# Edge pairs of half a group, two per trip, in the message sums of a two-layer graph kernel

## Chip, cores, metric

One core of one Trainium2 chip runs the whole program in one launch. The metric is the device time of one execution in microseconds (us).

## What is computed

Two layers run over 3125 nodes with 256 features and 50000 edges, sorted by target. Each layer adds a graph part and a linear attention to its input and sends the sum through a mixture of experts. What matters here is the graph part, a sum over edges:

```python
# layer 0: msg = top-32 of each row of feat @ W_neigh
summed = segment_sum(msg[src], dst, num_segments=n)
deg    = segment_sum(ones, dst, num_segments=n)
out    = feat @ W_self + summed / maximum(deg, 1)[:, None]
# layer 1: rows of x scaled by 1/sqrt(deg), summed over the edges, then @ W.T
```

Targets are skewed (`3125 * u ** 2`), so low node numbers have many edges. The attention of both layers has 8 heads with elu(q)+1 and elu(k)+1. Layer 0 follows it with two layer norms and a GELU network.

## The kernel before, in words

**Groups and pairs.** Nodes stand in 25 tiles of 128 rows (NT), handled as 5 chunks of 5 tiles (NC, CT). Edges stand in 49 groups (NG) of 1024, and a group is 8 columns of 128 edges (GT). A *pair* is a group and a target tile that it has edges for. The sum of a pair is 8 matrix products: a one-hot matrix (128 edges by 128 targets) times the gathered rows (128 edges by 257, the last column all ones for the degree). Each product in 32 bits is two MATMUL instructions in the trace.

**Gather.** GpSimd (POOL) fetches the rows of a group with 8 indirect DMAs (line 526) into one of 7 places of `ring` (R), and before it reuses a place it waits in `freed` until TensorE (PE) has used the group that was there. `landed` counts groups that have arrived. It is raised for a group once the next one has been issued.

**Pair loop.** `segment` stands once on VectorE (DVE, lines 962 to 979) and once on PE (lines 1495 to 1510). Both run a hardware loop whose bounds come from `seg_row` and whose trips are pairs. A trip of DVE reads a word of `pair_row` into registers (line 968), from which come the group, the tile of this pair and the tile of the pair before. It builds 4 one-hots into the first half of `oh` and 4 into the second (line 975), each half behind a wait until PE has used that half two halves ago (`half_used`, line 973). Then it adds the sum of the *pair before* from PSUM into `acc` (line 979). Two PSUM banks (6 and 7) take turns by pair. `half_used` begins at 2, so the first two halves don't wait. A trip of PE waits for `landed`, and before each half for `oh_half`.

```python
for h in range(2):
    v.wait_ge(S["half_used"], (n + n0) * 2 + (h + 1))
    for j in range(GH * h, GH * (h + 1)): ...            # 4 one-hots, line 975
v.wait_ge(S["added"], n + n0 + (1 + L))
v.tensor_tensor(r, r, ps[...pair before...], ALU.add)    # line 979
```

**Order of the work.** The trips are cut into 35 segments, laid by hand between the steps of the attention. In layer 0 each chunk has seven, called 0 to 6 here. On DVE segment 0 stands ahead of the queries (line 1093), 1 ahead of the division by the denominators (line 1101), 2 inside the first layer norm between its statistics (line 1114) and its scales (line 1118), 3 ahead of its multiplication (line 1125), 4 and 5 ahead of the second sum (line 1134), 6 inside the second layer norm. On PE segments 1 to 3 stand together ahead of the transposes of line 1391, 5 and 6 together behind the product of line 1593. ScalarE (ACT) normalizes with the scales (lines 728 and 740). In layer 1 a first loop over the chunks has three segments and a second loop has four: 0 ahead of the queries (line 1093), 1 ahead of line 1144 (then the reciprocal of line 1145, 8 us), 2 ahead of the addition of line 1155, 3 behind it. The last segment of either layer holds all groups from 34 on: in layer 0 it is segment 6 of the last chunk, so the end of the second layer norm comes after it on DVE. Behind the loop DVE adds the last pair (line 1166) and raises `agg_done`, on which the expert part of the layer rests.

**Lists.** Early in layer 0, `borders`, `steps`, `columns` and `words` (lines 917 to 958) build `pair_row` and `seg_row` on the chip from the lowest and highest target of each group: products of a step matrix (49 partitions by 1227) with columns, two products for each 512 columns (lines 1474 and 1475), then DVE operations on one partition. POOL's gather of group 3 waits for the finished list.

Of the kernel before, what the change touches and what calls it, by code (L numbers as in the profile page):

```python
# [12 lines left out]
P = 128  # L13
N = 3125
D = 256
# [17 lines left out]
MAXN = NG * NT + 2  # L33
# [54 lines left out]
def build(nc, a, out):  # L88
    ctx = ExitStack()
    with ctx:  # L90
# [20 lines left out]
        step = ring[0:NG, 3 * SLOT:3 * SLOT + MAXN]  # L111
        src = sb("src", [P, ET], I32)
        dst = sb("dst", [P, DW])
        pair_row = sb("pair_row", [1, MAXN], I32)
        g_row = ring[0:1, 3 * SLOT + MAXN:3 * SLOT + 2 * MAXN]
        w_row = ring[0:1, 3 * SLOT + 2 * MAXN:3 * SLOT + 3 * MAXN + 1]
        bi_row = sb("bi_row", [1, NG], I32)
        seg_row = sb("seg_row", [1, NC * PARTS + 1], I32)
        dg = ring[0:NG, SLOT:SLOT + GE].bitcast(I32)
        dn = ring[0:NG, SLOT + GE:SLOT + 2 * GE].bitcast(I32)  # L120
# [6 lines left out]
        sm = sb("sm", [NG, 12])  # L127
        smi = sb("smi", [NG, 3], I32)
# [173 lines left out]
        G_AT = (0, 2 * B, 7 * B)  # L302
        W_AT = (B, 6 * B, 7 * B + D)
# [159 lines left out]
        def _(gp):  # L463
# [26 lines left out]
            for L in range(2):  # L490
# [8 lines left out]
                if L == 1:  # L499

                    ntot = gp.value_load(bi_row[0:1, NG - 1:NG], min_val=1, max_val=MAXN)
                    off = gp.snap(ntot * 2 + 2)
# [337 lines left out]
        def _(v):  # L840
# [76 lines left out]
            def borders():  # L917
# [9 lines left out]
                do(v.scalar_tensor_tensor(delta, ln, -1.0, hi, ALU.add, ALU.subtract))  # L927
                v.sem_inc(S["pairs_prepared"], 1)

            def steps():  # L930
                v.wait_ge(S["pairs_summed"], 1)
                do(v.tensor_copy(bi, ps[0:NG, 7 * B + D:7 * B + D + 1]))
                do(v.tensor_copy(bi_row[:], ps[0:1, 7 * B + D + 4:7 * B + D + 4 + NG]))
# [5 lines left out]
                ch.link(v.memset(w_row[:, 0:1], NT))  # L939
                do(v.tensor_scalar(step, iota[0:NG, 0:MAXN], bi, None, ALU.is_ge))  # L940
                v.sem_inc(S["pairs_prepared"], 1)

            def columns():
                for k, q in enumerate(range(0, MAXN, 512)):
                    m = min(512, MAXN - q)
                    v.wait_ge(S["pairs_summed"], 2 + k)
                    ch.link(v.tensor_scalar(g_row[0:1, q:q + m], ps[0:1, G_AT[k]:G_AT[k] + m], float(NG - 1), None, ALU.min))
                    do(v.scalar_tensor_tensor(w_row[0:1, 1 + q:1 + q + m], ps[0:1, W_AT[k]:W_AT[k] + m], lo0[0:1, 0:1], iota[0:1, q:q + m], ALU.add, ALU.add))
                    v.sem_inc(S["pairs_listed"], 1)

            def words():
                do(v.scalar_tensor_tensor(g_row, g_row, float(1 << 5), w_row[:, 1:MAXN + 1], ALU.mult, ALU.add))
                do(v.tensor_scalar(g_row, g_row, float(1 << 7), None, ALU.mult))
                do(v.scalar_tensor_tensor(pair_row[:], w_row[:, 0:MAXN], float(1 << 19), g_row, ALU.mult, ALU.add))
# [7 lines left out]
            def segment(L, at, n0, k0, k1):  # L962

                s0 = v.value_load(seg_row[0:1, bass.ds(at, 1)], min_val=0, max_val=MAXN) if k0 == 0 else reached[0]
                s1 = v.value_load(seg_row[0:1, bass.ds(at + k1, 1)], min_val=1, max_val=MAXN)
                reached[0] = s1
                with v.Fori(s0, s1) as n:
                    pr = v.value_load(pair_row[0:1, bass.ds(n, 1)], min_val=0, max_val=((NT + 1) << 19) - 1)
                    g4 = v.snap(pr // (1 << 12) % 128 * GT, min_val=0, max_val=(NG - 1) * GT)
                    w128 = v.snap(pr % 4096, min_val=0, max_val=NT * P)  # L970
                    wp = v.snap(pr // (1 << 19) * AP_, min_val=0, max_val=NT * AP_)
                    for h in range(2):
                        v.wait_ge(S["half_used"], (n + n0) * 2 + (h + 1))
                        for j in range(GH * h, GH * (h + 1)):
                            i = v.tensor_scalar(oh[:, j, :], iota[:, bass.ds(w128, P)], dst[:, bass.ds(g4 + j, 1)], None, ALU.is_equal)  # L975
                        i.then_inc(S["oh_half"], 1)
                    v.wait_ge(S["added"], n + n0 + (1 + L))
                    r = acc[:, bass.ds(wp, AP_)]
                    v.tensor_tensor(r, r, ps[:, bass.ds(((n + n0 + 1) % 2) * B + 6 * B, AP_)], ALU.add).then_inc(S["added"], 1)  # L979

            for L in range(2):
# [90 lines left out]
                else:  # L1072
                    v.wait_ge(S["sums_begun"], 16 * (NC + 1))
                    n0 = v.snap(v.value_load(bi_row[0:1, NG - 1:NG], min_val=NG, max_val=MAXN))
# [305 lines left out]
        def _(pe):  # L1380
# [86 lines left out]
            mm(ps[0:NG, 7 * B + D:7 * B + D + 1], tri[0:NG, 0:NG], cnt, start=True, stop=True)  # L1467
            mm(ps[0:1, 7 * B + D + 4:7 * B + D + 4 + NG], cnt, tri[0:NG, 0:NG], start=True, stop=True).then_inc(S["pairs_summed"], 1)
# [26 lines left out]
            def segment(L, at, n0, k0, k1):  # L1495

                s0 = pe.value_load(seg_row[0:1, bass.ds(at, 1)], min_val=0, max_val=MAXN) if k0 == 0 else reached[0]
                s1 = pe.value_load(seg_row[0:1, bass.ds(at + k1, 1)], min_val=1, max_val=MAXN)
                reached[0] = s1
                with pe.Fori(s0, s1) as n:  # L1500
                    pr = pe.value_load(pair_row[0:1, bass.ds(n, 1)], min_val=0, max_val=((NT + 1) << 19) - 1)
                    g = pe.snap(pr // (1 << 12) % 128, min_val=0, max_val=NG - 1)
                    pe.wait_ge(S["landed"], g + (NG * L + 1))
                    pe.sem_inc(S["idle_t"], 1)
# [261 lines left out]
```

## Time and profile before

| what | value |
|---|---|
| median of 3 runs | 1738.41 us (1738.12 to 1739.19) |
| the profiled execution, own time | 1739.52 us |
| its span, first to last instruction | 1737.8 us |
| mean granted clock of PE, share of full | 0.865 |
| busy: PE, DVE, POOL, ACT | 76%, 50%, 53%, 22% |
| layer 0, first to last pair product | 167.7 to 631.1 us |
| layer 1, last pair product ends | 1371.5 us |

The span begins with the dense parts of layer 0 and the lists (to about 165 us), then come attention and pairs of layer 0 (to 640 us), routing and experts (to 850), the same for layer 1 (pairs to 1372 us) and its experts (to the end). Busy shares are averages over these stages. The trace shows the program's instructions with their start, their duration and what ended the idle time ahead of them. "issue" is time for which it shows no cause, here mostly register work of the sequencer, whose instructions are listed by line as DVEq or PEldq.

### The profile page before, as it was taken

How to read it: one execution, taken by the hardware profiler on the slowest of the kernel's cores; microseconds unless marked ns; L12 is line 12 of the kernel's file. 1: busy time of each engine (PE TensorE's matmuls, PEld its weight loads, DVE VectorE, ACT ScalarE, POOL GpSimd, SP SyncE). 2: the span in 40 equal slices, each digit the busy share in tenths (PEclk: the TensorE clock that was granted, in tenths of full speed). 3: DMA queues.
4: the chain of work that ended last, by engine and by line, in shares of the span. 5: the costliest groups of instructions: out<-in, count | busy, mean ns of one | idle time of the engine just before them, and what ended most of it. 6: DMA issues, size and time to landing. Idle time of an engine off the chain costs nothing.

```text
span 1737.8 us, 24537 instructions
## 1 busy us (share of the span) xinstructions
PE 1327.1 (76%) x5630; PEld 1030.1 (59%) x5631; DVE 873.9 (50%) x2988; ACT 388.3 (22%) x634; POOL 914.0 (53%) x954
## 2 busy tenths in 40 slices
PE   4778788887879957068278887777799881599996
PEld 3656666676767747057245655655577681366674
DVE  7974555555655566348532336665665442031314
ACT  3522223121220013057132110000000140233321
POOL 3127777777777710526677777777767103101111
PEclk8988989999999985579579898888899985799998
DMA  8614343343343310189364443444333104333410
GB/s 306 244 57 118 105 118 107 116 118 105 103 125 114 105 31 1 67 247 326 115 207 119 120 134 119 120 118 118 100 93 103 31 1 169 111 116 98 132 67 23
DMA packets 102917, 205.29 MB, mean 118 GB/s; under 512 B 20931, under 2 KB 64380, under 8 KB 101833
## 3 DMA queue, kind: packets, MB, share of 16 engines
q0 software_dynamic: 46048, 118.34, 23.1%
q1 hardware_dynamic: 56808, 86.27, 14.7%
q8 instruction: 22, 0.36, 0.1%
q14 instruction: 39, 0.31, 0.1%
HBM read 164.28 MB, written 50.09 MB: 123 GB/s over the span
## 4 chain that ended last, share of the span: by engine, by line
PE 36%; DVE 6%; issue 3%; ACT 2%; DMA 1%; POOL 1%; SPq 1%; DVEq 1%; POOLq 0%; ACTq 0%
PE ps L1508 13%; PE ps L1703 6%; PE ps L1692 6%; DVE TE L1145 2%; PE ps L1490 2%; PE ps L1397 2%; PE ps L1605 2%; PE ps L1619 1%; POOL slots L548 1%; PE ps L1391 1%; SPq L394 1%; DMA acc<-both 1%; PE ps L1518 1%; DVE X L1187 1%; PE ps L1639 1%
## 5 line engine op out<-in xcount | busy, mean ns | idle before, releaser
L1508 PE MATMUL ps<-ring,oh 128*128 x2336 | 576.7, 403 | 84.9 <-DVE oh L975 80.0
L1508 PEld LDWEIGHTS ps<-ring,oh 128*128 128x128 f32 x2336 | 460.3, 201 | 196.1 <-issue 126.2
L526 POOL DMA_INDIRECT ring<-both,src x392 | 376.6, 961 | 127.5 <-issue 118.8
L526 POOL DMA_INDIRECT ring<-table,src x392 | 377.2, 962 | 118.4 <-issue 116.1
L975 DVE TENSOR_SCALAR oh<-iota,dst 128x128 f32 x1168 | 261.0, 312 | 333.8 <-PE ps L1508 244.4
L548 POOL DMA_INDIRECT slots<-X,sidx x50 | 50.2, 1003 | 202.4 <-DVEq L1285 98.5
L567 POOL DMA_INDIRECT out_dram<-Wk,oidx x32 | 31.4, 982 | 209.6 <-DVEq L1345 188.2
L1703 PE MATMUL ps<-ring,acc 128*128 128x256 f32 (+1 forms) x512 | 112.6, 381 | 0.8 <-ACT acc L828 0.8
L1692 PE MATMUL ps<-xT,ring 128*128 128x489 f32 x256 | 108.6, 583 | 1.1 <-issue 1.1
L1703 PEld LDWEIGHTS ps<-ring,acc 128*128 128x128 f32 (+1 forms) x512 | 94.2, 185 | 17.5 <-ACT acc L828 1.5
L1327 DVE TENSOR_TENSOR Wk<-ps,lng 128x768 f32<-128x768 f32 x7 | 6.7, 957 | 192.4 <-PE ps L1703 192.4
L1391 PE MATMUL ps<-ident,XN 128*128 128x128 f32 x200 | 36.0, 346 | 70.5 <-ACT XN L598 38.1
L1692 PEld LDWEIGHTS ps<-xT,ring 128*128 128x128 f32 x256 | 49.5, 194 | 56.0 <-issue 55.5
L1391 PEld LDWEIGHTS ps<-ident,XN 128*128 128x128 f32 x200 | 32.2, 187 | 71.5 <-issue 44.5
L828 ACT ACTIVATE acc<-ps,b 128x489 f32<-128x489 f32 x64 | 42.8, 668 | 141.0 <-PE ps L1692 140.8
L556 POOL DMA_INDIRECT both<-ring,eidx x44 | 43.1, 980 | 52.2 <-DVE ring L1314 36.8
L1605 PE MATMUL ps<-wm,Kb 128*128 128x256 f32 x100 | 34.4, 521 | 46.3 <-DVE Kb L1148 46.3
L979 DVE TENSOR_TENSOR acc<-acc,ps x146 | 60.7, 416 | 0.0
L1605 PEld LDWEIGHTS ps<-wm,Kb 128*128 128x128 f32 x100 | 26.8, 274 | 53.9 <-issue 48.2
L1397 PE MATMUL ps<-wqkv,xT 128*128 128x512 f32 x100 | 46.2, 619 | 8.0 <-ACT xT L593 8.0
L712 ACT ACTIVATE TE<-ps 128x1280 f32<-128x1280 f32 x10 | 12.4, 1237 | 176.8 <-PE ps L1490 176.7
L1490 PE MATMUL ps<-xT,wqkv 128*128 128x512 f32 (+3 forms) x160 | 47.4, 451 | 2.1 <-DVE KV L1026 1.1
(323 smaller groups left out, 1741.9 us busy)
## 6 DMA issues: line engine op xcount, KB each, us to landing
ring<-w_dram SPq DMA_DIRECT2D x16, 1024.0 KB, 7.0
slots<-acc SPq DMA_DIRECT2D x4, 1820.0 KB, 7.9
xT<-xnT_d SPq DMA_DIRECT2D x10, 640.0 KB
ring<-table,src POOLq DMA_INDIRECT x392, 2.8
ring<-both,src POOLq DMA_INDIRECT x392, 2.8
ring<-ew_dram SPq DMA_DIRECT2D x32, 192.5 KB, 3.8
ring<-slots SPq DMA_DIRECT2D x10, 520.0 KB, 6.3
acc<-ew_dram SPq DMA_DIRECT2D x24, 192.5 KB, 5.9
```

The lines of the kernel that those rows point to most:

```text
L526: gp.indirect_dma_start(ring4[:, g % R, j, 0:D], None, table[L], bass.IndirectOffsetOnAxis(ap=src[:, t:t + 1], axis=0)).then_inc(slot_in[g ...
L548: gp.indirect_dma_start(slots[L], bass.IndirectOffsetOnAxis(ap=sidx[:, t:t + 1], axis=0), X[:, t, :], None, bounds_check=slots[L].shape[0] ...
L556: gp.indirect_dma_start(both, bass.IndirectOffsetOnAxis(ap=eidx[:, u % 4, k:k + 1], axis=0), both0[u % 4][:, k, :], None, bounds_check=N - ...
L975: i = v.tensor_scalar(oh[:, j, :], iota[:, bass.ds(w128, P)], dst[:, bass.ds(g4 + j, 1)], None, ALU.is_equal)
L979: v.tensor_tensor(r, r, ps[:, bass.ds(((n + n0 + 1) % 2) * B + 6 * B, AP_)], ALU.add).then_inc(S["added"], 1)
L1391: i = tp(ps[:, at + k * CN + j * P:at + k * CN + (j + 1) * P], srcb[:, j, k * P:(k + 1) * P], ident[:])
L1397: i = mm(ps[:, j * B:(j + 1) * B], xT[:, k, j * P:(j + 1) * P], wqkv[:, k, D:3 * D], start=k == 0, stop=k == KD - 1)
L1490: i = mm(ps[:, m * CN + a0:m * CN + a1], stationary(q, m), moving(q)[:, a0:a1], start=q == k(m)[0], stop=q == k(m)[-1])
L1508: i = mm(ps[:, bass.ds(((n + n0) % 2) * B + 6 * B, AP_)], oh[:, j, :], ring[:, bass.ds((g % R) * (GT * AP_) + j * AP_, AP_)], start=j == 0 ...
L1605: i = mm(o_, QT[:, q * CN + j * P:q * CN + (j + 1) * P], Mx[:, q, :], start=q == 0, stop=q == 1)
L1692: i = mm(ps[:, (2 + m % 4) * B:(2 + m % 4) * B + CAP], w11[:, s, k, m * P:(m + 1) * P], xb1T[:, k, 0:CAP], start=k == 0, stop=k == KD - 1)
L1703: i = mm(ps[0:rws, at:at + D], h1[:, m, t * P:t * P + rws], w21[:, s, m, :], start=m == 0, stop=m == MT - 1)
```

## The change

A pair becomes half a group (512 edges, 4 products) and a tile. A trip of the loop takes two pairs: the first goes to PSUM bank 6 and the first half of `oh`, the second to bank 7 and the second half. A trip of DVE reads two words, and for each pair builds 4 one-hots and then waits until PE has used the half before (the new wait on `half_used` with `p + 2`) and adds that half's sum. The list is built over 98 half groups by one product for each 512 columns (2452 columns), and the pair word carries the same three fields. Segments now end at half the running count of pairs. Segment 34 holds group 34 alone, and groups 35 to 48 stand in a segment of their own behind the attention loop, on both engines, in both layers. `freed` waits for `half_used` by pairs of half groups.

```diff
-MAXN = NG * NT + 2
+NH = 2 * NG
+GHE = GH * P
+MAXN = NH * NT + 2
+TRIPS = MAXN // 2
+VB = 32
...
                 def freed(g):
-                    n = gp.value_load(bi_row[0:1, g:g + 1], min_val=1, max_val=MAXN)
-                    gp.wait_ge(S["half_used"], n * 2 + off)
+                    n = gp.value_load(bi_row[0:1, 2 * g + 1:2 * g + 2], min_val=1, max_val=MAXN)
+                    gp.wait_ge(S["half_used"], n + off)
...
             def steps():
...
-                ch.link(v.tensor_copy(seg_row[:, 1:parts], bi_row[:, 0:parts - 1]))
-                ch.link(v.tensor_copy(seg_row[:, parts:parts + 1], bi_row[:, NG - 1:NG]))
+                do(v.tensor_scalar(bh_row[:], bi_row[:], 1, None, ALU.arith_shift_right))
+                ch.link(v.tensor_copy(seg_row[:, 1:parts + 1], bh_row[:, 0:2 * parts].rearrange("p (g h) -> p g h", h=2)[:, :, 1]))
+                do(v.tensor_scalar(bh_row[:, NH - 1:NH], bi_row[:, NH - 1:NH], 1, None, ALU.add))
+                do(v.tensor_scalar(seg_row[:, parts + 1:parts + 2], bh_row[:, NH - 1:NH], 1, None, ALU.arith_shift_right))
...
             def columns():
...
-                    ch.link(v.tensor_scalar(g_row[0:1, q:q + m], ps[0:1, G_AT[k]:G_AT[k] + m], float(NG - 1), None, ALU.min))
-                    do(v.scalar_tensor_tensor(w_row[0:1, 1 + q:1 + q + m], ps[0:1, W_AT[k]:W_AT[k] + m], lo0[0:1, 0:1], iota[0:1, q:q + m], ALU.add, ALU.add))
+                    do(v.scalar_tensor_tensor(pair_row[0:1, 1 + q:1 + q + m], ps[0:1, V_AT[k]:V_AT[k] + m], lo0[0:1, 0:1], iota[0:1, q:q + m], ALU.add, ALU.add))
...
             def words():
-                do(v.scalar_tensor_tensor(g_row, g_row, float(1 << 5), w_row[:, 1:MAXN + 1], ALU.mult, ALU.add))
-                do(v.tensor_scalar(g_row, g_row, float(1 << 7), None, ALU.mult))
-                do(v.scalar_tensor_tensor(pair_row[:], w_row[:, 0:MAXN], float(1 << 19), g_row, ALU.mult, ALU.add))
+                do(v.tensor_scalar(turn, pair_row[:, 0:MAXN], VB - 1, 19, ALU.bitwise_and, ALU.logical_shift_left))
+                do(v.scalar_tensor_tensor(pair_row[:, 0:MAXN], pair_row[:, 1:MAXN + 1], float(1 << 7), turn, ALU.mult, ALU.add))
...
             def segment(L, at, n0, k0, k1):      # DVE
...
                 with v.Fori(s0, s1) as n:
-                    pr = v.value_load(pair_row[0:1, bass.ds(n, 1)], ...)
...
-                    for h in range(2):
-                        v.wait_ge(S["half_used"], (n + n0) * 2 + (h + 1))
-                        for j in range(GH * h, GH * (h + 1)):
-                            i = v.tensor_scalar(oh[:, j, :], ...)
+                    words = [v.value_load(pair_row[0:1, bass.ds(n * 2 + p, 1)], ...) for p in range(2)]
+                    for p in range(2):
...
+                        v.wait_ge(S["half_used"], (n + n0) * 2 + (p + 1))
+                        for j in range(GH):
+                            i = v.tensor_scalar(oh[:, GH * p + j, :], ...)
                         i.then_inc(S["oh_half"], 1)
-                    v.wait_ge(S["added"], n + n0 + (1 + L))
-                    r = acc[:, bass.ds(wp, AP_)]
-                    v.tensor_tensor(r, r, ps[:, bass.ds(((n + n0 + 1) % 2) * B + 6 * B, AP_)], ALU.add).then_inc(S["added"], 1)
+                        v.wait_ge(S["half_used"], (n + n0) * 2 + (p + 2))
+                        v.sem_inc(S["idle_v"], 1)
+                        v.wait_ge(S["added"], (n + n0) * 2 + (p + 1 + L))
+                        r = acc[:, bass.ds(wp, AP_)]
+                        v.tensor_tensor(r, r, ps[:, (7 - p) * B:(7 - p) * B + AP_], ALU.add).then_inc(S["added"], 1)
...
                 ch.end(NC)
+                segment(L, NC * PARTS, n0, 0, 1)
...
             for k, q in enumerate(range(0, MAXN, 512)):      # PE
                 m = min(512, MAXN - q)
-                mm(ps[0:1, G_AT[k]:G_AT[k] + m], ones[0:NG, 0:1], step[:, q:q + m], start=True, stop=True)
-                mm(ps[0:1, W_AT[k]:W_AT[k] + m], delta, step[:, q:q + m], start=True, stop=True).then_inc(S["pairs_summed"], 1)
+                mm(ps[0:1, V_AT[k]:V_AT[k] + m], delta, step[:, q:q + m], start=True, stop=True).then_inc(S["pairs_summed"], 1)
...
             def segment(L, at, n0, k0, k1):      # PE
...
-                    for h in range(2):
-                        pe.wait_ge(S["oh_half"], (n + n0) * 2 + (h + 1))
-                        for j in range(GH * h, GH * (h + 1)):
-                            i = mm(ps[:, bass.ds(((n + n0) % 2) * B + 6 * B, AP_)], oh[:, j, :],
-                                   ring[...], start=j == 0, stop=j == GT - 1)
+                    for p in range(2):
+                        g = pe.snap(words[p] // (1 << 12) % P, min_val=0, max_val=NH - 1)
+                        pe.wait_ge(S["landed"], g // 2 + (NG * L + 1))
+                        pe.sem_inc(S["idle_t"], 1)
+                        pe.wait_ge(S["oh_half"], (n + n0) * 2 + (p + 1))
+                        for j in range(GH):
+                            i = mm(ps[:, (6 + p) * B:(6 + p) * B + AP_], oh[:, GH * p + j, :],
+                                   ring[...], start=j == 0, stop=j == GH - 1)
                         i.then_inc(S["half_used"], 1)
...
+                segment(L, NC * PARTS, n0, 0, 1)      # behind the loop over the chunks
```

## Rows read from the trace of the kernel before

**Rows 1.** The page, busy time by engine
```profile
PE 1327.1 (76%) x5630; PEld 1030.1 (59%) x5631; DVE 873.9 (50%) x2988; ACT 388.3 (22%) x634; POOL 914.0 (53%) x954
```

**Rows 2.** Gather line 526 in layer 0, with what its engine waited for
```profile
L526 POOL DMA_INDIRECT ring<-table,src x392: 942/946/1918, 121.7 to 618.5; - x196
...
  PE ps L1508: 1.8, 6
```

**Rows 3.** Pair products, line 1508, whole span; durations in ns
```profile
L1508 PE MATMUL ps<-ring,oh x2336: 377/380/792, 167.7 to 1371.2; 128*128 x195
```

**Rows 4.** What POOL waited for, 1250 to 1360 us: total, times, longest
```profile
POOL ring L526 <- PE ps L1508: 5.5, 4, 4.6
```

**Rows 5.** What PE waited for, 165 to 640 us
```profile
PE ps L1508 <- DVE oh L975: 55.4, 13, 7.6
```

**Rows 6.** Busy time by stretch, both tails: span, PE, PEld, DVE, ACT, POOL, clock
```profile
534.00:631.00 97.00, 96.60 (x416) 76.64 (x416) 56.26 (x232) 1.78 (x4) 64.76 (x69) 1.00 0.33 93
1263.00:1371.00 108.00, 107.05 (x462) 84.84 (x461) 63.22 (x253) 0.00 (x0) 68.87 (x72) 1.00 0.31 89
```

**Rows 7.** Timeline, DVE in the tail of layer 1: start, us, what
```profile
1342.50 0.42 DVE L979 TENSOR_TENSOR acc<-acc,ps  x1
...
1344.00 0.95 DVE L975 TENSOR_SCALAR oh<-iota,dst 128x128 f32 x4 [1.08 <-PE ps L1508]
...
1372.10 0.42 DVE L1166 TENSOR_TENSOR acc<-acc,ps  x1 [2.85 <-PE ps L1508]
```

**Rows 8.** Register work of line 968 on DVE's sequencer, ns
```profile
L968 DVEq TENSOR_LOAD <-pair_row x146: 299/304/317, 164.6 to 1365.4; - x146
L968 DVEq FUSED_REGOPS  x146: 183/197/197, 164.9 to 1365.8; - x146
```

**Rows 9.** Timeline, chunk 0 of layer 0, PE and DVE
```profile
167.71 3.64 PE L1508 MATMUL ps<-ring,oh 128*128 x16
...
176.04 0.18 DVE L1101 TENSOR_SCALAR den<-ps 128x40 f32<-128x40 f32 x1
...
184.86 1.93 DVE L975 TENSOR_SCALAR oh<-iota,dst 128x128 f32 x8 [2.06 <-issue]
186.12 9.88 PE L1508 MATMUL ps<-ring,oh 128*128 x32 [6.35 <-DVE oh L975]
...
186.88 0.17 DVE L1118 RECIPROCAL rt<-rt 128x5 f32<-128x5 f32 x1
...
190.31 0.87 DVE L975 TENSOR_SCALAR oh<-iota,dst 128x128 f32 x4 [2.95 <-PE ps L1508]
...
195.83 1.25 PE L1391 MATMUL ps<-ident,TE 128*128 128x128 f32 x10
...
211.52 1.49 DVE L1134 TENSOR_TENSOR Wk<-Hs,ps 128x1280 f32<-128x1280 f32 x1 [3.08 <-PE ps L1593]
...
218.83 5.42 PE L1508 MATMUL ps<-ring,oh 128*128 x16 [3.98 <-DVE oh L975]
...
233.00 3.74 PE L1508 MATMUL ps<-ring,oh 128*128 x16
```

**Rows 10.** Line 1573, the product ahead of segment 0, 165 to 640 us
```profile
L1573 PE MATMUL ps<-ws,xT x94: 379/379/379, 164.7 to 457.1; 128*128 128x256 f32 x94
```

**Rows 11.** Timeline, PE and DVE at both ends of layer 0's tail
```profile
523.74 10.03 PE L1508 MATMUL ps<-ring,oh 128*128 x32 [3.76 <-DVE oh L975]
...
628.60 0.18 DVE L1118 RECIPROCAL rt<-rt 128x5 f32<-128x5 f32 x1
...
639.80 0.42 DVE L1166 TENSOR_TENSOR acc<-acc,ps  x1 [2.28 <-issue]
```

**Rows 12.** Timeline, layer 1: products, line 1144, segment 2 of the last chunk
```profile
970.72 8.74 PE L1397 MATMUL ps<-wqkv,xT 128*128 128x512 f32 x20
...
1102.61 1.49 DVE L1144 TENSOR_SCALAR TE<-ps 128x1280 f32<-128x1280 f32 x1 [0.48 <-PE ps L1490]
...
1262.48 7.34 PE L1508 MATMUL ps<-ring,oh 128*128 x32
```

**Rows 13.** Timeline, the lists: DVE, POOL
```profile
127.16 0.84 DVE L940 TENSOR_SCALAR ring<-iota,sm 49x1227 f32<-49x1227 int16 x1
...
155.25 0.11 POOL L523 MEMSET ring<- 128x8 f32 x1 [1.46 <-DVEq L955]
```

**Rows 14.** Busy time by stretch, layer 0's routing: PE beside its clock
```profile
670.00:680.00 10.00, 8.60 (x40) 8.20 (x41) 5.91 (x34) 5.53 (x11) 0.00 (x0) 0.50 0.00 0
```

More of the change, by code:

```diff
@@ L110, in build @@
         SLOT = GT * AP_
-        step = ring[0:NG, 3 * SLOT:3 * SLOT + MAXN]
+        step = ring[0:NH, 3 * SLOT:3 * SLOT + MAXN]
         src = sb("src", [P, ET], I32)
         dst = sb("dst", [P, DW])
[L114 to L120, printed above, removed]
+        pair_row = sb("pair_row", [1, MAXN + 1], I32)
+        turn = step[0:1, :].bitcast(I32)
+        bi_row = sb("bi_row", [1, NH], I32)
+        bh_row = sb("bh_row", [1, NH], I32)
+        seg_row = sb("seg_row", [1, NC * PARTS + 2], I32)
+        dg = ring[0:NH, SLOT:SLOT + GHE].bitcast(I32)
+        dn = ring[0:NH, SLOT + GHE:SLOT + 2 * GHE].bitcast(I32)
         tri = sb("tri", [P, P])
@@ L499, in _ @@
                 if L == 1:
-                    ntot = gp.value_load(bi_row[0:1, NG - 1:NG], min_val=1, max_val=MAXN)
-                    off = gp.snap(ntot * 2 + 2)
+                    trips = gp.value_load(seg_row[0:1, NC * PARTS + 1:NC * PARTS + 2], min_val=1, max_val=TRIPS)
+                    off = gp.snap(trips * 2 + 2)
                 else:
@@ L926, in borders @@
                 ch.link(v.scalar_tensor_tensor(cnt, hi, 1.0, lo, ALU.add, ALU.subtract))
-                do(v.scalar_tensor_tensor(delta, ln, -1.0, hi, ALU.add, ALU.subtract))
+                do(v.scalar_tensor_tensor(delta, ln, float(VB - 1), hi, ALU.add, ALU.subtract))
                 v.sem_inc(S["pairs_prepared"], 1)
@@ L962, in segment @@
             def segment(L, at, n0, k0, k1):
-                s0 = v.value_load(seg_row[0:1, bass.ds(at, 1)], min_val=0, max_val=MAXN) if k0 == 0 else reached[0]
-                s1 = v.value_load(seg_row[0:1, bass.ds(at + k1, 1)], min_val=1, max_val=MAXN)
+                s0 = v.value_load(seg_row[0:1, bass.ds(at, 1)], min_val=0, max_val=TRIPS - 1) if k0 == 0 else reached[0]
+                s1 = v.value_load(seg_row[0:1, bass.ds(at + k1, 1)], min_val=1, max_val=TRIPS)
                 reached[0] = s1
@@ L1495, in segment @@
             def segment(L, at, n0, k0, k1):
-                s0 = pe.value_load(seg_row[0:1, bass.ds(at, 1)], min_val=0, max_val=MAXN) if k0 == 0 else reached[0]
-                s1 = pe.value_load(seg_row[0:1, bass.ds(at + k1, 1)], min_val=1, max_val=MAXN)
+                s0 = pe.value_load(seg_row[0:1, bass.ds(at, 1)], min_val=0, max_val=TRIPS - 1) if k0 == 0 else reached[0]
+                s1 = pe.value_load(seg_row[0:1, bass.ds(at + k1, 1)], min_val=1, max_val=TRIPS)
                 reached[0] = s1
                 with pe.Fori(s0, s1) as n:
[L1501 to L1504, printed above, removed]
-                    for h in range(2):
-                        pe.wait_ge(S["oh_half"], (n + n0) * 2 + (h + 1))
-                        for j in range(GH * h, GH * (h + 1)):
-                            i = mm(ps[:, bass.ds(((n + n0) % 2) * B + 6 * B, AP_)], oh[:, j, :],
-                                   ring[:, bass.ds((g % R) * (GT * AP_) + j * AP_, AP_)], start=j == 0, stop=j == GT - 1)
+                    words = [pe.value_load(pair_row[0:1, bass.ds(n * 2 + p, 1)], min_val=0, max_val=((NT + 1) << 19) - 1) for p in range(2)]
+                    for p in range(2):
[5 more added lines that the diff above has]
+                            i = mm(ps[:, (6 + p) * B:(6 + p) * B + AP_], oh[:, GH * p + j, :],
+                                   ring[:, bass.ds((g % (2 * R)) * (GH * AP_) + j * AP_, AP_)], start=j == 0, stop=j == GH - 1)
                         i.then_inc(S["half_used"], 1)
@@ L1719, in halves @@
         return w.reshape(KD, P, -1).transpose(1, 0, 2)
-    dgrp = _np.pad(g["dst"], (0, ep), mode="edge").reshape(NG, GE)
+    dgrp = _np.pad(g["dst"], (0, ep), mode="edge").reshape(NH, GHE)
     ew = _np.zeros((E0, P, EW), _np.float32)
@@ L1733 @@
         "dgrp": dgrp,
-        "dnext": _np.concatenate([dgrp[1:], _np.full((1, GE), NT * P, dgrp.dtype)]),
+        "dnext": _np.concatenate([dgrp[1:], _np.full((1, GHE), (NT - VB) * P, dgrp.dtype)]),
         "wn": halves(g["L0_gnn_W_neigh"]),
```

45 lines of the change are left out of this document (22 added, 23 removed).

## The prediction, made before the changed kernel ran

> **What bounds the kernel now.** I read the page first: PE is the busiest engine, POOL and DVE stand near a half [rows 1]. These are averages, so I went to the stages in which pairs are worked off. In layer 0 POOL issues its 392 gathers from 121.7 to 618.5 us, 1.27 us each, 10.1 us a group, and waits for PE 1.8 us in all [rows 2]. In layer 1 its first real wait for a used place comes late, 5.5 us [rows 4]. So POOL runs at its own pace and is nearly, not quite, the limit. PE in the attention loop of layer 0 waits for one-hots, 55.4 us, and next to nothing else [rows 5]: there the chain DVE, ACT, PE sets the time. In both tails (the last segment, 28 pairs) PE is busy all the time at the full clock, 2.4 GHz [rows 6]. The 2336 MATMULs are 146 pairs of 16, 73 a layer [rows 3]. A tail pair is 16 MATMULs in 3.74 us, half of it 1.87 us (97 us for 416) [rows 6]. With 28 pairs behind it, the tail of layer 0 starts at 523.7 us, the first trip being 2.4 us slow, and ends at 631.1 [rows 6, 11].
>
> **Counts.** From the sorted targets I counted 73 pairs of whole groups and 122 of half groups, 61 trips. The loop segments held 45 pairs in 34 segments, and 28 in the last. Now segments 0 to 33 hold 39 trips, segment 34 holds 2, the new one 20. By chunk of layer 0 the trips were 7, 8, 10, 10, 10 and the tail; they become 7, 7, 9, 8, 10 and the tail (two of the last 10 are group 34). PE thus has 12 trips fewer in a layer, 24 x 3.74 = 90 us less work.
>
> **What the wait adds.** Before, DVE in a trip waits only for halves of the trip before; it can finish a trip that PE has not begun, and go on with the attention. Now it waits, for the second pair, until PE has done this trip's first half. Behind that wait on DVE stand the add, the next trip, and at a segment's end the whole attention work of DVE, for which ACT and then PE wait.
>
> A trip by itself. The last wait of the kernel shows what comes after PE's half: PE ends at 1371.54 (start 1371.16 and 380 ns [rows 3]) and the add starts at 1372.10 [rows 7], so 0.5 us. From the add's start (1342.50) to the next trip's first one-hot (1344.00) are 1.50 us, 1.08 of them with DVE idle [rows 7]: the loop's branch, the load of the word, its use. The new trip loads two words. One costs 0.30 us of load and 0.20 of register work [rows 8], with its gaps 0.6. From the first one-hot to PE's start are 1.26 us (184.86 to 186.12) [rows 9]. The cycle is 1.26 + 1.87 (first half) + 0.5 + 1.5 + 0.6 = 5.7 us, against 3.74 of products: PE stands 2 us in each trip. Pauses of this length cost clock now and then; with a mean clock near 0.9 the half is 2.1 us and the trip **6.0 us**. Bounds: 5.2 (the second load half hidden, the waits cheaper) and 7.6 (the half at half clock, 3.74). The Trainium skill, "Advanced Engine Details and Errata", section "Sequencer Loop", says that other engine instructions can be read and queued while a control instruction executes; by that the second load would be free, the trip 5.4 us and the sum some 25 us lower (42 trips). The idle 1.08 us between add and one-hot [rows 7] speaks against it here.
>
> **Layer 0, chunk 0**, all segments one trip before and after, 65.3 us from 167.71 to 233.00 [rows 9]. Delays against the old times, each on the chain that sets the next:
> - Segment 0: the queries come after the half: +0.9.
> - Segment 1: DVE now stands until PE's first half of it is done, and line 1101 (176.04) starts near 180.0: +4.0. The second load adds 0.6 to the next segment: +4.6 at PE's start of segment 2 (186.12).
> - Segment 2: PE comes from a pause and runs slowly; its first half ends 4.1 us after its start (190.31 less 0.1) [rows 9]. Line 1118 used to start 0.76 us after PE; now 4.13 + 0.5 + 0.3 = 4.95. So +8.8, and ACT behind it.
> - Segment 3: DVE enters only then (2.4 us to the one-hots), so line 1391 (195.83) comes at +7.6 to +9.2, say +8.4.
> - Segments 4, 5: line 1134 (211.52) waits for half of segment 5: +10.8; PE's start of segment 6 (218.83) +11.4.
> - Segment 6: as segment 2, another 4.3, +15.7; with the load, the next chunk begins +16.3.
>
> The chunk takes 81.6 us. In later chunks PE also pauses about 4 us ahead of segment 0, which costs 2 us of clock: 83.6 for seven single trips, and 6.0 for each further one. Chunks 0 to 3: 81.6 + 83.6 + 95.6 + 89.6 = 350.4. Before, line 1573 ends for the last chunk at 457.5 [rows 10], so they took 289.8 from 167.7. That is +60.6. Chunk 4 to its segment 6: before 66.3 (457.4 to 523.74), after 51.1 + 11.4 + 2 + 12 = 76.5, +10.2. So segment 6 begins at 594.5. It has two trips; the rest of the second layer norm, which lay behind the tail (8.9 us of DVE, from 628.60 to 637.5 [rows 11]), now lies between it and the new segment. Two trips, ACT's 2.6, DVE's 5.3 and the entry make 24.3: 618.8. Twenty trips of 6.0 end at 738.8, where 631.1 stood. Line 1166 follows 0.6 after the last product instead of at 639.8 [rows 11]; its add ends at 739.8, before at 640.2. The moved layer norm is so already in the sum. **Layer 0: +99.6.**
>
> **Layer 1.** The first loop is covered: DVE's waits fall where PE's keys and values products run for 8.7 us (layer 1, line 1397) [rows 12]; only loads (5 x 0.6) and the two-trip segment at its end (+3.3) show, less one pair of 3.74: +2.6. In the second loop segment 1 stands ahead of line 1144, which began with PE's first product (1102.61) [rows 12]: +2.5 where one trip stays one, +3.3 where two stay two, -2.5 where two become one; two trips in segment 0 cost +3.0; segments 2 and 3, three pairs and 11.2 us or two pairs with a wait and 11.8 us, become 10.4: from segment 2's start a half (1.87), 0.5, the addition of line 1155 (0.3 and 1.5), 1.15 to the one-hots and 1.26 make 6.6, then a trip of 3.74. By chunk +1.0, +4.6, +2.4, +1.8, +0.5: +10.3. The end, from the last y product: before 29 pairs, 109.0 us (1262.5 [rows 12] to 1371.5); now 6.6 to segment 3, 22 trips of 6.0, 0.7 of entry, less 2.3 after the last half: 137.0, +28.0. **Layer 1: +40.9.**
>
> **Lists.** Products move 2452 columns as before (2 x 1227). The step costs twice 0.84 [rows 13] and four small DVE operations come in, +1.3 on the path to PE; the words work on 2452 columns instead of 1227, which costs POOL a longer wait than its 1.46 [rows 13] but no longer on the path. Shorter reductions in `borders` save 1.6 us under a product of PE that ends later. **+1.5.** POOL: at 8 us or more a group the gathers keep ahead; seven groups behind the loop cost 72 us, less than the tail.
>
> **Sum.** 1739.5 (this execution; span 1737.8 and 1.7 around it, 1.1 above the median of the runs) + 99.6 + 40.9 + 1.5 = **1881.5 us**.
>
> **Rivals.** (1) *The clock stays down* in the tails. For: in layer 0's routing PE is busy 8.6 of 10 us with pauses of 1.4 us and has the clock at 0.50, the lower level of 1.2 GHz [rows 14]. Then 42 trips of 7.6: 42 x 1.6 = +67, 1949 us. The Trainium skill, "TensorE: Matmul & The Clock Gate", section "A second HAM failure mode: psum-queue depth-cycling", describes such idling between groups of products, with the clock going to and fro. Against: at half clock the pauses close, and steady work brought the full clock back within the first trips of both tails [rows 6, 11].
> (2) *The attention hides the wait* as in layer 1's first loop, and only the tails grow: layer 0 +18 (20 trips and the moved layer norm) less 22 for six pairs, layer 1 +28 less 4: about 1760 us. Against: PE waits for DVE in just these segments [rows 5].
> (3) *Faster.* Place: the cycle in the tail. If DVE gets from PE's half to the next one-hots within the other half, 1.87 us, PE stays the bound, and 90 us of products go. POOL then sets the end: in layer 1 group 48 lands at 1359.3, and six halves, 11.2 us, from the release of group 47 at 1356.6 end at 1367.8, 3.7 earlier, with 5.9 of POOL's waits gone; in layer 0 0.4 and the 8.9 of layer norm: 1722 us. It decides at a cycle of 3.74 us; the rows make 5.7. The Trainium skill, "Perfetto Trace Analysis", section "Identifying the Most-Contended Engine", says to optimize the engine with the highest occupancy first. That is PE [rows 1], and the change does so; without POOL's floor 90 us less would be 1650.
> (4) *The list is not what I counted*: with more trips all prices rise, 6 us a trip.
>
> **How the numbers follow.** Forecast 0.78, (1) 0.08, (2) 0.07, (3) 0.05, 0.02 for a balance near no change. The range: low, tail trips of 5.2 (42 x 0.8 = -34), half of the five chunk delays of 16.3 (-41) and nothing for layer 1's loops and the lists (-14) give 1793; high is (1). So 1795 to 1950; left out are (2), (3), the balance and the far ends. Faster than 0.2% (3.5 us, about what a measurement can tell) 0.05, same 0.02, slower 0.93.
>
> **What would show it.** MATMULs of the pairs 1952 instead of 2336, one-hots 976, adds 244 and 2. Trips in the tails 5.7 to 6 us apart, DVE in each waiting for PE and PE for DVE, PE's clock there below 1. Line 1118 about 5 us after PE's start of segment 2 instead of 0.76. POOL waiting for PE in tens of us. `agg_done` of layer 0 near 740 us. I am wrong if tail trips stay near 3.7 us, or if DVE passes segments 1, 2 and 6 without waiting for PE's first half.

## The result and the profile after

The changed kernel takes **1882.15 us** (median of 4 runs, 1878.35 to 1885.87), the kernel before 1738.72 beside it: a ratio of 1.0825, 95% interval 1.0803 to 1.0847. The profiled execution has a span of 1876.6 us against 1737.8, and a mean granted clock of PE of 0.846 against 0.865.

The page of the changed kernel, busy time by engine and three groups of instructions (busy, mean ns | idle time ahead of them, and what ended it):

```profile
PE 1283.3 (68%) x5244; PEld 985.8 (53%) x5245; DVE 872.0 (46%) x2894; ACT 388.4 (21%) x634; POOL 915.7 (49%) x954
...
L1513 PE MATMUL ps<-ring,oh 128*128 x1952 | 534.3, 434 | 263.8 <-DVE oh L978 259.5
...
L978 DVE TENSOR_SCALAR oh<-iota,dst 128x128 f32 x976 | 219.9, 302 | 276.4 <-issue 183.1
L984 DVE TENSOR_TENSOR acc<-acc,ps 128x257 f32 x244 | 102.7, 421 | 276.4 <-PE ps L1513 275.6
```

The products fell from 2336 [rows 3] to 1952, and PE is busy for 44 us less than in [rows 1]. It stands 259.5 us waiting for one-hots, though, and DVE stands 275.6 us ahead of its adds waiting for PE: each has idle time that the other ends. Neither engine is busier than before; the two alternate.

The tail of layer 0, PE (start, duration, what; in brackets the idle time ahead and what ended it):

```profile
606.32 5.82 PE L1513 MATMUL ps<-ring,oh 128*128 x16 [12.88 <-DVE oh L978]
613.93 3.74 PE L1513 MATMUL ps<-ring,oh 128*128 x16 [1.78 <-DVE oh L978]
619.67 5.42 PE L1513 MATMUL ps<-ring,oh 128*128 x16 [2.00 <-DVE oh L978]
626.12 3.74 PE L1513 MATMUL ps<-ring,oh 128*128 x16 [1.03 <-DVE oh L978]
631.86 3.74 PE L1513 MATMUL ps<-ring,oh 128*128 x16 [2.00 <-DVE oh L978]
637.61 5.42 PE L1513 MATMUL ps<-ring,oh 128*128 x16 [2.01 <-DVE oh L978]
...
722.93 5.42 PE L1513 MATMUL ps<-ring,oh 128*128 x16 [2.00 <-DVE oh L978]
```

Each line is a trip. Where [rows 6] had PE busy 96.60 of 97 us at the full clock, a trip now starts 5.74 us after the one before (3.74 of products, 2.00 of waiting), or 6.4 to 7.3 after one of 5.42, which ran partly at the lower clock; seven of the twenty are such. The mean is (728.35 - 606.32) / 20 = 6.10 us, and the granted clock of the stretch 0.90. In layer 1 the twenty trips of the same segment are shorter: 5.63 us at the full clock, 5.92 in the mean, and seven of the twenty again ran partly at the lower clock.

```profile
1402.66 3.74 PE L1513 MATMUL ps<-ring,oh 128*128 x16 [1.89 <-DVE oh L978]
1408.31 5.42 PE L1513 MATMUL ps<-ring,oh 128*128 x16 [1.90 <-DVE oh L978]
```

DVE in the third of layer 0's trips shows what the 2.00 are:

```profile
618.61 0.87 DVE L978 TENSOR_SCALAR oh<-iota,dst 128x128 f32 x4 [1.93 <-PE ps L1513]
619.40 0.42 DVE L984 TENSOR_TENSOR acc<-acc,ps 128x257 f32 x1
619.82 0.87 DVE L978 TENSOR_SCALAR oh<-iota,dst 128x128 f32 x4
622.69 0.42 DVE L984 TENSOR_TENSOR acc<-acc,ps 128x257 f32 x1 [2.00 <-PE ps L1513]
625.06 0.88 DVE L978 TENSOR_SCALAR oh<-iota,dst 128x128 f32 x4 [1.95 <-issue]
```

The add at 622.69 is the one behind the new wait. Only then come the branch, two word loads (1.95 us without work) and the one-hots for which PE stands. In chunk 0 of layer 0 the same wait holds back the attention:

```profile
187.13 5.51 PE L1513 MATMUL ps<-ring,oh 128*128 x16 [9.54 <-DVE oh L978]
...
191.23 0.42 DVE L984 TENSOR_TENSOR acc<-acc,ps 128x257 f32 x1 [3.17 <-PE ps L1513]
191.57 0.18 DVE L1123 RECIPROCAL rt<-rt 128x5 f32<-128x5 f32 x1
...
243.04 6.55 PE L1513 MATMUL ps<-ring,oh 128*128 x16 [4.22 <-DVE oh L978]
```

Line 1123 is line 1118 of [rows 9]. It starts 4.44 us after PE's segment 2 instead of 0.76. PE's first pair of chunk 1 (243.04) comes 79.05 us after that of chunk 0 (163.99), instead of 65.3 [rows 9].

**Where the time went.** Of the 138.8 us between the spans, layer 0 to its last add has 89.0 (640.2 to 729.17; 3.7 less before its first pair, 92.7 more from there on). Layer 1, from its first gather to its last product, has 49.9 (515.5 to 565.4). The stages between and behind make -0.1.

### The profile page after: what moved, and what is told of

Same layout as the page of the kernel before. It is cut to its first block, busy times and chain, and to the rows that moved or that the text cites. A ratio compares the mean times of both kernels' runs of the same rounds, so it can differ in the third digit from the quotient of the medians.

```text
span 1876.6 us, 24103 instructions
## 1 busy us (share of the span) xinstructions
PE 1283.3 (68%) x5244; PEld 985.8 (53%) x5245; DVE 872.0 (46%) x2894; ACT 388.4 (21%) x634; POOL 915.7 (49%) x954
## 4 chain that ended last, share of the span: by engine, by line
PE 28%; DVE 7%; issue 5%; DVEq 5%; ACT 2%; DMA 1%; POOL 1%; SPq 1%; POOLq 0%; ACTq 0%
PE ps L1513 8%; PE ps L1709 6%; PE ps L1698 6%; DVEq L971 2%; DVE TE L1150 2%; PE ps L1495 2%; PE ps L1403 2%; PE ps L1610 2%; PE ps L1625 1%; DVE oh L978 1%; POOL slots L551 1%; DVEq L978 1%; SPq L397 1%; DMA acc<-both 1%; DVE X L1193 1%
## 5 line engine op out<-in xcount | busy, mean ns | idle before, releaser
L1513 PE MATMUL ps<-ring,oh 128*128 x1952 | 534.3, 434 | 263.8 <-DVE oh L978 259.5
L1513 PEld LDWEIGHTS ps<-ring,oh 128*128 128x128 f32 x1952 | 418.6, 219 | 375.2 <-issue 302.7
L978 DVE TENSOR_SCALAR oh<-iota,dst 128x128 f32 x976 | 219.9, 302 | 276.4 <-issue 183.1
L984 DVE TENSOR_TENSOR acc<-acc,ps 128x257 f32 x244 | 102.7, 421 | 276.4 <-PE ps L1513 275.6
```

Of the source, the lines that this page charges most:

```text
L978: i = v.tensor_scalar(oh[:, GH * p + j, :], iota[:, bass.ds(w128, P)], dst[:, bass.ds(g4 + j, 1)], None, ALU.is_equal)
L984: v.tensor_tensor(r, r, ps[:, (7 - p) * B:(7 - p) * B + AP_], ALU.add).then_inc(S["added"], 1)
L1513: i = mm(ps[:, (6 + p) * B:(6 + p) * B + AP_], oh[:, GH * p + j, :], ring[:, bass.ds((g % (2 * R)) * (GH * AP_) + j * AP_, AP_)], start=j ...
```

## The experiments

Nine kernels ran. The kernel before was measured beside each of them on the same chip. Its median went from 1738.09 to 1740.27 us between these sets, so a difference between two kernels of different sets can be off by some 2 us.

**1. The wait, taken out of the changed kernel.** The sum added is that of the pair of the same place in the trip before, so the wait that the one-hots need anyway covers it. The list is shifted by two words for this, and a layer ends with two adds.

```
                         v.wait_ge(S["half_used"], (n + n0) * 2 + (p + 1))
+                        v.sem_inc(S["idle_v"], 1)
+                        v.wait_ge(S["added"], (n + n0) * 2 + (p + 1 + 2 * L))
+                        r = acc[:, bass.ds(wp, AP_)]
+                        v.tensor_tensor(r, r, ps[:, (6 + p) * B:(6 + p) * B + AP_], ALU.add).then_inc(S["added"], 1)
                         for j in range(GH):
...
-                        v.wait_ge(S["half_used"], (n + n0) * 2 + (p + 2))
...                      # and, behind it, the add
```

> The changed kernel, but a trip adds the pair of the same place in the trip before (two pairs back) ahead of its one-hots, so the wait for the trip's own first half falls away; half pairs, two words a trip and the moved segment stay. Theory A (the wait makes DVE and PE take turns): DVE runs at its own pace, 1.2 us for two words, twice 0.87 and 0.42, some 0.6 of register work, so about 4.5 us a trip in the tails instead of 6.1 (42 trips, -67 us), and the delays of the attention loops mostly go (-50 to -75): 1740 to 1765 us. Rival B (the second word and the second add are the cost, wherever the wait stands): 1870 to 1885.

Measured: 1728.52 us (8 runs), a ratio of 0.994 (0.9919 to 0.996). That is 153.6 us below the changed kernel and just below the kernel before. PE and DVE in its tail:

```profile
576.95 3.74 PE L1513 MATMUL ps<-ring,oh 128*128 x16 [0.47 <-DVE oh L982]
581.32 3.74 PE L1513 MATMUL ps<-ring,oh 128*128 x16 [0.63 <-DVE oh L982]
...
627.05 8.50 PE L1513 MATMUL ps<-ring,oh 128*128 x24 [4.72 <-POOLq L538]
```

And DVE in one of these trips, with the first add of the next:

```profile
575.88 0.87 DVE L982 TENSOR_SCALAR oh<-iota,dst 128x128 f32 x4
576.81 0.42 DVE L980 TENSOR_TENSOR acc<-acc,ps 128x257 f32 x1
577.21 0.87 DVE L982 TENSOR_SCALAR oh<-iota,dst 128x128 f32 x4
579.79 0.42 DVE L980 TENSOR_TENSOR acc<-acc,ps 128x257 f32 x1 [1.71 <-PE ps L1513]
```

A trip is 4.2 to 4.5 us: DVE's own 2.6 us of work and 1.7 between trips. The last three pairs wait 4.72 us for POOL's word that group 48 is there (line 538). So without the wait, DVE's pace and, at the end, the gathers are next. Of the 90 us of products that the change removes, 10 us came out. The forecast of 1740 to 1765 was too high.

**2. The wait, put alone into the kernel before**, ahead of its add: DVE waits until PE has used the first half of this trip. The sum added stays that of the pair before.

```
+                    v.wait_ge(S["half_used"], (n + n0) * 2 + 3)
+                    v.sem_inc(S["idle_v"], 1)
                     v.wait_ge(S["added"], n + n0 + (1 + L))
```

> The kernel before, with one wait more: ahead of its add a trip of DVE waits until PE has done this trip's own first half. Nothing else. Theory A: a trip in the tails is 1.87 (half) + 0.5 + 1.5 + 1.26 = 5.1 us instead of 3.74 (57 trips, +80), the loops get 50 to 75 later: 1860 to 1900 us. Rival B (it is the added work of DVE): within 10 us of 1739.

Measured: 1953.39 us, 1.1249 (1.1212 to 1.1287), more than the 1860 to 1900 expected. The tail of layer 1, DVE:

```profile
1502.49 0.42 DVE L981 TENSOR_TENSOR acc<-acc,ps  x1 [2.22 <-PE ps L1510]
1503.99 1.66 DVE L975 TENSOR_SCALAR oh<-iota,dst 128x128 f32 x8 [1.07 <-PE ps L1510]
1507.80 0.42 DVE L981 TENSOR_TENSOR acc<-acc,ps  x1 [2.16 <-PE ps L1510]
```

A trip grows from 3.74 to 5.31 us. Of the 213 us, that is 88 for the 56 tail trips; the other 125 lie in the loops, with 45 trips a layer. A wait inside the trip is by itself enough for everything that the change cost, with 146 trips here and 122 there.

**3. The price of a word load, in the changed kernel**: a third load, its value unused.

```
                 with v.Fori(s0, s1) as n:
...
+                    v.value_load(pair_row[0:1, bass.ds(n * 2, 1)], min_val=0, max_val=((NT + 1) << 19) - 1)
```

> The changed kernel with a third word loaded in each trip of DVE and not used. Theory A: the loads lie on the turn between DVE and PE, 0.5 to 0.6 us for each of 42 tail trips and most of the 80 others: +40 to +65, 1920 to 1945 us. Rival (the sequencer works ahead, loads are hidden): within 5 us of 1882.

Measured: 1964.94 us, 1.1299 (1.1269 to 1.1329), 83 more than the changed kernel and 20 above the upper end of what was expected.

```profile
713.92 3.74 PE L1514 MATMUL ps<-ring,oh 128*128 x16 [2.50 <-DVE oh L979]
720.10 3.74 PE L1514 MATMUL ps<-ring,oh 128*128 x16 [2.43 <-DVE oh L979]
726.32 5.40 PE L1514 MATMUL ps<-ring,oh 128*128 x16 [2.48 <-DVE oh L979]
```

A trip at full clock takes 6.2 instead of 5.74 us, in layer 1 6.26 instead of 5.63, and eight of the twenty here ran partly at the lower clock. 122 trips at 0.5 to 0.6 make 61 to 73 of the 83 us. The mean clock fell as well (0.839 against 0.846); how much of the rest is the clock and how much the chunks wasn't separated.

**4. The price of a word load, in the kernel before**: a second load of the same word, its value unused.

> The kernel before, with a second load of the pair's word in each of DVE's 73 trips a layer, its value unused; nothing waits more than before. Measured so far: a third load in the changed kernel lengthened a full-clock tail trip by 0.56 us, and the kernel with late adds has DVE idle 1.70 us for two loads between trips. Theory A (a load lies on DVE's chain, and the kernel before has DVE just in step with PE: from PE's half to the next trip's first products DVE needs 5.6 us and PE 5.6): tail trips of 4.2 to 4.3 instead of 3.74, 28 a layer, and part of the 45 a layer in the loops: 1770 to 1800 us. Theory B (DVE's sequencer works ahead, or DVE has slack without the wait inside the trip): 1739 to 1743 us.

Measured: 1776.45 us, 1.0213 (1.0195 to 1.0231), so +37. The tail of layer 0, DVE:

```profile
642.65 0.87 DVE L976 TENSOR_SCALAR oh<-iota,dst 128x128 f32 x4 [1.70 <-PE ps L1509]
643.99 0.87 DVE L976 TENSOR_SCALAR oh<-iota,dst 128x128 f32 x4 [0.46 <-PE ps L1509]
...
646.92 1.70 DVE L976 TENSOR_SCALAR oh<-iota,dst 128x128 f32 x8 [1.69 <-issue]
...
650.71 0.88 DVE L976 TENSOR_SCALAR oh<-iota,dst 128x128 f32 x4 [1.71 <-PE ps L1509]
```

Two trips take 8.06 us instead of 7.48, 0.29 each; DVE's idle time ahead of the one-hots is 1.70 instead of 1.08 [rows 7]. The 0.62 is the price of a load, and the kernel before had slack for half of it. Note the bracket: at 642.65 it names PE, at 646.92 "issue", with the same length. What ends the idle time there is the sequencer. Theory A holds, with somewhat less than its 4.2 us a trip.

**5. The moved segment, undone in the changed kernel**: segment 34 holds groups 34 to 48 again.

```
+                do(v.tensor_scalar(seg_row[:, parts:parts + 1], bh_row[:, NH - 1:NH], 1, None, ALU.arith_shift_right))
...
-                segment(L, NC * PARTS, n0, 0, 1)      # on DVE and on PE
```

> The changed kernel with groups 35 to 48 put back into the last segment of the attention loop. Theory A: layer 0's second layer norm goes behind the tail again, +9 to +11, and PE's pause of 12.9 us ahead of the tail shrinks to 2, -11: within 4 us of 1882. Rival C (the moved segment is a good part of the loss): 1870 or less.

Measured: 1864.40 us, 1.0723 (1.0691 to 1.0755), 17.8 less than the changed kernel. Its last add of layer 0 starts at 717.99 instead of 728.75. PE in that tail:

```profile
602.18 3.74 PE L1513 MATMUL ps<-ring,oh 128*128 x16 [1.81 <-DVE oh L979]
607.73 3.74 PE L1513 MATMUL ps<-ring,oh 128*128 x16 [1.80 <-DVE oh L979]
613.28 3.74 PE L1513 MATMUL ps<-ring,oh 128*128 x16 [1.82 <-DVE oh L979]
```

Theory A falls. These trips are 5.55 us apart, not 5.74, and 3 of the 22 are slow, where 7 of the 20 were. In layer 1 nothing of this shows: the trips are 5.63 us apart with and without the move, and 6 of 22 are slow. Of the 12.5 us between the two profiled executions, 10.8 lie in layer 0.

**6. The moved segment, alone in the kernel before.**

> The kernel before, with groups 35 to 48 in a segment of their own behind the attention loop; pairs, list and waits as before. Theory A (the moved segment costs what the second layer norm leaves PE without work, some 12 us, less the 9 us by which that norm no longer stands behind the tail; the clock comes back within the first trips): +3 to +5 us in layer 0, under 1 in layer 1: 1741 to 1746 us. Rival C (the segment costs by itself the 17.8 us that its return to the loop took off the changed kernel, most of it in layer 0): 1752 to 1758 us. If A holds, the larger sum in the changed kernel is from the two together: half-idle trips and a clock that does not come back after the long pause.

Measured: 1746.84 us, 1.0041 (1.0026 to 1.0055), so +7.2 (4.5 to 9.6): between the theories, nearer to A. The profile's row for the entry of the moved tail in layer 0:

```profile
545.99 9.86 PE L1509 MATMUL ps<-ring,oh 128*128 x32 [10.85 <-DVE oh L975]
```

PE stands 10.85 us, and its first two trips take 9.86 instead of 7.48 at the full clock. The last product ends at 645.8, 14.7 later than before, and the last add starts 0.6 after it (646.35) instead of 8.7 (639.80 [rows 11]): +6.6 in layer 0. My +3 to +5 had left out the slow start. In the changed kernel the move costs 10.6 more than here.

**7. The clock, in the changed kernel.** Seven products of 128 columns without use behind the two pairs of each trip of the moved segment, so that PE's pauses are filled.

```
                         i.then_inc(S["half_used"], 1)
+                    for _ in range(fill):                # 7 in the moved segment, else 0
+                        mm(ps[:, 0:P], ident[:], tri[:], start=True, stop=True)
```

> The changed kernel, with 7 products of 128 columns without use ahead of each pair's 4 products in the segment behind the attention loop, 20 trips a layer or so, written to a bank that nothing reads then; they cost PE about 0.4 us at the full clock for each pair, and fill part of the 2.0 us that PE stands in a trip. Theory A (DVE's chain sets the trip at 5.7 us, and the mean of 6.1 is from trips at the lower clock, 5.42 us of products each): with PE less idle these slow trips go, 4 to 8 us a tail, unless the filling comes between one-hots and products and adds itself (0.4 us and more a pair): then +10 to +30 us in all. Rival (slow trips come whatever PE does in the pauses): the tails take no less, 1882 us or more, with slow trips as many as before (about one in five).

Measured: 1866.82 us, 1.0747 (1.0732 to 1.0761), 15.3 less than the changed kernel, with more work on PE. The expectation puts the products ahead of each pair; in the kernel that ran they stand once a trip, behind both pairs, and so not between one-hots and products. They take 1.72 us a trip, not 0.4 a pair. The tail of layer 0:

```profile
606.25 5.77 PE L1513 MATMUL ps<-ring,oh 128*128 x16 [12.86 <-DVE oh L978]
611.86 1.72 PE L1517 MATMUL ps<-tri,ident 128*128 128x128 f32 x14
613.87 3.74 PE L1513 MATMUL ps<-ring,oh 128*128 x16 [0.29 <-DVE oh L978]
617.45 1.72 PE L1517 MATMUL ps<-tri,ident 128*128 128x128 f32 x14
619.63 3.74 PE L1513 MATMUL ps<-ring,oh 128*128 x16 [0.46 <-DVE oh L978]
```

Only the first trip is slow now, in layer 1 none. The cycle stays 5.77 us, the pace of DVE's chain, and the granted clock of the segment rises from 0.90 to 0.98, in layer 1 to 1.00. The twenty trips take 115.4 us instead of 122.0, in layer 1 110.9 instead of 118.4: that makes 14.1 of the 15.3 us, and is what the slow trips cost in the two tails.

**8. Late adds and the move undone together.**

> The changed kernel with late adds (the sum of the pair of the same place in the trip before, no wait inside the trip), and groups 35 to 48 back in the last segment of the attention loop. The late adds alone measured 1728.5 us. Theory A (the end is set by the gathers: the moved norm was free there, since PE waited for group 48 anyway; now the norm stands behind the tail again): +4 to +9 us in layer 0, 1732 to 1738 us. Rival (the return takes off what it took off the changed kernel): 1711 to 1720 us.

Measured: 1736.49 us, 0.9983 (0.9974 to 0.9992), 8 more than with late adds alone: Theory A. Once the tail ends with a wait for group 48, moving the layer norm ahead of it is a gain.

**9. Late adds, and a landed group told of earlier**, half a group of gathers sooner.

```
                     for j in range(GT):
                         t = g * GT + j
+                        if j == GT // 2 and g >= LAG:
+                            arrived(g - LAG)
...
                     fetch(g)
-                    if g >= LAG:
-                        arrived(g - LAG)
```

> The changed kernel with late adds, and POOL tells of a landed group after 4 of the 8 gathers of the next one instead of after all 8. Theory A (both tails end with a wait for landed groups, 4.7 us in layer 0 and 7.0 in layer 1, while group 47 has long been in its place): the first of these waits goes, 3 to 5 us a layer: 1719 to 1724 us. Rival (the transfer of the group is late itself, and POOL now stands and waits for it, so that all gathers shift): 1728 us or more.

Measured: 1728.36 us, 0.9938 (0.9922 to 0.9954), no gain. The end of layer 0's gathers and of its pairs:

```profile
616.63 3.74 PE L1513 MATMUL ps<-ring,oh 128*128 x16 [3.38 <-POOLq L540]
620.59 2.00 PE L1513 MATMUL ps<-ring,oh 128*128 x8 [0.22 <-issue]
627.73 7.65 PE L1513 MATMUL ps<-ring,oh 128*128 x24 [5.13 <-POOLq L540]
```

The last of POOL's gathers in layer 0:

```profile
622.32 0.95 POOL L531 DMA_INDIRECT ring<-table,src  x1 [0.30 <-issue]
623.57 0.95 POOL L531 DMA_INDIRECT ring<-table,src  x1 [0.30 <-issue]
```

The pairs ahead of the last three don't run earlier (the last of them at 620.59, at 620.33 with late adds alone), and those three wait for group 48, whose last gather POOL issues at 623.57 and for which PE starts at 627.73. I had placed the late release at the wrong group: only the last one counts. From that last gather to PE's start are 4.16 us, with late adds alone 4.15 (622.90 to 627.05), so the earlier word changes nothing there. The time, 1728.36 against 1728.52, lies in the rival's range. A little of its delay shows: from the first gather to the last, POOL takes 501.8 instead of 500.5 us in layer 0 and 495.6 instead of 494.2 in layer 1.

## Why the prediction was right, and where it was not

Forecast 1881.5, measured 1882.15, so the sum is right to 0.7 us; its terms are not, and they cancel: in the profiled execution (1878.35 us) layer 0 is 6.9 us below its term, layer 1 9.0 above and the stretch with the lists 5.2 below. The mechanism was right; that the total came so close is luck.

- **The mechanism** (PE and DVE take turns because of the wait inside the trip) is shown: the wait taken out, in another order of the adds, gives 153.6 us back (1); put alone into the kernel before, it costs 213.1 (2).
- **The tail trip**: 5.7 us at the full clock and 6.0 in the mean foretold, 5.74 and 6.10 measured in layer 0, 5.63 and 5.92 in layer 1. The mean was a guess at the clock; the filling (7) shows that it was the clock, 14 us in both tails.
- **The second load**: +0.6 foretold, 0.62 of idle time measured (4), 0.5 to 0.6 for a third load (3). The Trainium skill, "Advanced Engine Details and Errata", section "Sequencer Loop", has other engine instructions read and queued while a control instruction executes; a load without cost in the kernel before would have been 1739.65 instead of 1776.45 us. No run here shows DVE at work through the load: it stands 0.62 us longer though the value is unused.
- **Layer 0**: +99.6 foretold from its first pair on, +92.7 measured. The miss is in the loop. The chunks took 79.05, 82.0, 92.1 and 87.9 us, where 81.6, 83.6, 95.6 and 89.6 stood: 9.3 too many in four chunks. In chunk 0 segment 2 (foretold +4.6, measured +4.7) and line 1118 (+8.8, +8.4) were right; segment 3 delayed line 1391 by 7.1, not 8.4, and the next chunk began 13.8 late, not 16.3. I had put every trip after a pause at the full price of a slow first half. The entry of the new tail was right, 23.9 for 24.3.
- **The lists**: +1.5 foretold, and the first pair product came 3.7 earlier in the changed kernel (163.99 against 167.71). The runs confirm neither the size nor the sign, because the kernels spread by as much: the first pair product starts at 163.8 to 167.3 us in the seven kernels with the new list and at 165.7 to 167.7 in the four with the old one. What the sum left out is the clock. Two of the old list's products in the kernel before:

```profile
128.20 1.01 PE L1474 MATMUL ps<-ring,ones 49*1 49x512 f32 x2 [1.67 <-DVEq L941]
...
129.91 1.71 PE L1474 MATMUL ps<-ring,ones 49*1 49x512 f32 x2
```

The new list's products in the changed kernel, all at the full clock, and the same products in the kernel of experiment 5, 1.7 us slower:

```profile
130.57 4.27 PE L1480 MATMUL ps<-ring,sm 98*1 98x512 f32 x10 [2.89 <-DVEq L946]
```

```profile
129.89 5.97 PE L1480 MATMUL ps<-ring,sm 98*1 98x512 f32 x10 [3.08 <-DVEq L947]
```

- **Layer 1**: +40.9 foretold, +49.9 measured. Up to the first y product of the second loop 5.1 were foretold and 9.6 measured: DVE's wait also holds back the addition of line 1018 (now 1023) between the loops and the entry of segment 1. Before, DVE added there (1035.84) while PE still had the last pair to do; after, it comes behind the second wait (1128.70). The other chunks gave 11.1 for 7.8, the end 29.2 for 28.0.
- **The move**: I took it as already in the sum, 8.9 us of layer norm either way. Undone, it gave back 17.8 (5), 7.2 of which it costs in the kernel before too (6). Nearly all of it is in layer 0, where a trip of the moved segment takes 5.74 us and one of the loop's last segment 5.55: over 20 trips that is 4 us. DVE's idle time between add and one-hots differs by as much (1.93 and 1.72 us), with the same instructions; why stays open. The lower clock has part of the rest (7 slow trips of 20 against 3 of 22); how much wasn't measured.
- **The rivals**: (1) did not happen. The clock didn't stay down; it fell for single trips and came back, 0.90 in the mean of either tail. The Trainium skill, "TensorE: Matmul & The Clock Gate", section "A second HAM failure mode: psum-queue depth-cycling", describes this coming and going between groups of products: the trace agrees (3.74 and 5.42 us). (2) is refuted: chunks 0 to 3 of layer 0 grew by 51 us. (3) is what the late adds come near to: without the wait, the gathers set the end, 1722 foretold for that case and 1728.5 measured, although DVE's chain is 4.3 us and not under 3.74. Layer 1 gained the 9.6 us of that rival (515.5 to 505.9), layer 0 only 3.9 of 9.3 (640.2 to 636.3): POOL issues its last gather there at 622.90 instead of 618.5 [rows 2], and the last three pairs take 8.50 us, where they would take 5.6 at the full clock. The Trainium skill, "Perfetto Trace Analysis", section "Identifying the Most-Contended Engine", has the most-contended engine optimized first, TensorE being judged by the busy share of its weight loads, among others, and not by that of its products. That is PE by either (76% and 59% [rows 1]); with the wait gone as well, 90 us of products taken from it gave 10. (4) did not happen either: 1952 MATMULs, 976 one-hots and 244 adds are 122 pairs a layer, as counted.
- **POOL** waits for PE 108.1 us in 26 stops, more than the tens of us foretold, and PE doesn't wait for it.

The fastest version found is the change with late adds, 1728.5 us, 0.6% below the kernel before (experiment 9 is level with it).

## What to carry to other kernels

When two engines pass buffers to and fro, count the cycle from one engine's finish to its next start through the other, and compare it with the work of the first; a wait on the partner's current result inside the trip puts that whole cycle on the path, and a wait for the result of the trip before does not. Less work on the busiest engine was worth only what lay above the next floor, here the gathers and DVE's pace. And where PE pauses in each trip, its clock is one more term: fill the pauses, or shorten them, before you judge the rest.

## What was not expected of the hardware

- Products without use made the program 15.3 us faster: with 1.72 us of them in each trip of the moved segment its trips of 5.42 us vanished.
- Regular pauses of 1.8 to 2.5 us cost the full clock in some trips and not in others: 3 trips of 22 were slow with pauses of 1.80 us, 6 of 22 and 7 of 20 with about 1.9, 7 of 20 with 2.00, 8 of 20 with 2.45.
- Where the trace names PE ahead of a one-hot, the sequencer can be the cause: 1.70 us stand there under either name.
- The same ten MATMULs of the list took 4.27 us in one kernel and 5.97 in another. The pause ahead was about the same (2.89 and 3.08 us); the twenty products that came before them had run slowly in the first (6.27 us) and at the full clock in the second (4.58).
